# Routed experts of a decoder layer on one Trainium2 core: 79 blocks of 128 rows become 49 whole blocks and 23 blocks of two 64-row halves

## The chip, the core and the metric

The kernel runs on one core of a Trainium2 chip. A core has a matrix engine (PE, with its weight loads shown as PEld), a vector engine (DVE), a scalar engine (ACT), GpSimd (POOL) and a queue engine (SP) that only issues transfers. Each engine works through its own list of instructions in order, and the lists meet at semaphores. The metric is the device time of one execution in microseconds (us); lower is better.

## What is computed

The reference is one decoder layer on x of 16 x 128 tokens by 256: self-attention, cross-attention, and a mixture of experts. The change is in the mixture alone. For each of the 2048 tokens (h is the normalised row, 256 wide):

```python
probs = softmax(h @ router_w.T)                 # 16 experts
top_vals, top_idx = top_k(probs, 4)             # 4 experts per token, weights renormalised
g = h @ w_gate[e]; u = h @ w_up[e]              # 256 -> 176, for the chosen experts e
y = (silu(g) * u) @ w_down[e]                   # 176 -> 256
routed = sum over the 4 chosen e of weight * y
shared = silu(h @ sh_gate) * (h @ sh_up) @ sh_down   # 256 -> 704 -> 256, all tokens
out = x + routed + sigmoid(h @ sh_gate_w) * shared
```

Which tokens go to which expert is known only on the chip. 2048 tokens times 4 experts are 8192 rows of routed work.

## The kernel before, in words

`mixture` comes after the two attentions. Its stages overlap:

- **Shared expert, first half.** PE works through units of the shared expert (`hidden(u)`, then `down(u - 2)`), 12 units early (EARLY) and 12 after the routed experts. ACT takes each unit out of the accumulators, POOL multiplies (`product`) and makes the low part (`low_part`).
- **Routing tables, on DVE, beside the first half.** DVE finds the top four, PE counts per expert (`rank_sums`, L1537 and L1539), and DVE turns the counts into slots (L1372 to L1377). Each expert's rows are padded up to a multiple of 128, so that each block of 128 slots belongs to one expert. That needs at most 8192 / 128 + 15 = 79 blocks (NBLK), and the program always runs 79. DVE then builds one-hot rows (L1409, L1410), PE multiplies them into a table (L1549), and from it DVE makes `dest` and `token` (L1426, L1427): for each slot where its result goes, and which token it reads. `expert_i` (L1429 to L1432) holds the expert of each block. Nearly every DVE instruction here goes through the helper `then`, which makes the next one wait for its end.
- **Between the stages.** When `token` is there, POOL issues the first 6 gathers (AHEAD_G, L1174), and only behind them the `low_part` of the last early unit, on which PE's last `down` of this half waits. DVE waits for that `down`, adds the shared result (`shared_out(1)`, L1397), computes `share` (the weights of the four experts, L1436 and L1437), and then enters the routed loop.
- **Routed loop.** One block passes through: POOL gathers 128 rows (indirect DMA, L1174); PE transposes them (2 transposes, L1575); ACT copies out (L1276); PE multiplies by gate and up of the block's expert, read from `wx` at an index that a register holds (2 products of 128x352, L1583; the register is loaded by `value_load`, L1564); ACT takes silu (L1281); DVE multiplies (L1444); PE transposes the 176 columns as 2 times 88 (L1593); DVE copies out (L1449); PE multiplies by the down weights (2 products of 256 columns, L1602); ACT copies into `ys` (L1287); POOL scatters it to `slot_rows` in DRAM (L1208). In pass i of the loop, PE does the transposes of block i, gate and up of block i - 1, the second transposes of block i - 2 and down of block i - 3. Accumulators are doubled, rows in and out have a ring of 8 (RING).
- **After the loop.** SP waits until all results are in DRAM and reads them back in token order; DVE adds them up with `share` (L1457) while PE, ACT and POOL do the other 12 units of the shared expert.

Full fp32 products appear in the profile as two MATMUL records each, a transpose as one.

Of the kernel before, what the change touches and what calls it, by code (L numbers as in the profile page):

```python
# [16 lines left out]
I32 = mybir.dt.int32  # L17
# [31 lines left out]
NBLK = TOPK * TOK // P + NE - 1  # L49
# [918 lines left out]
def mixture(nc, io, g, out, tmp):  # L968
# [19 lines left out]
    sg = sb("silu_gate", [P, 2, TT])  # L988
    h = sb("h_full", [P, 2, TT])
    hhi = sb("h_hi", [P, 2, TT], F32R)  # L990
    hlo = sb("h_lo", [P, 2, TT], F32R)

# [27 lines left out]
    counts_i = sb("counts_i", [P, 2, NE], I32)  # L1020
    padded = sb("padded", [P, NE])
    ends = sb("ends", [P, NE])
    starts = sb("starts", [P, NE])
    where = sb("where", [P, TOPK, NB])
# [16 lines left out]
    passed = hot[0:1, 0:NBLK * NE].rearrange("p (n e) -> p n e", e=NE)  # L1041
    expert = sb("expert", [1, NBLK])
    expert_i = sb("expert_i", [1, NBLK], I32)
# [33 lines left out]
    y_used, x_final = sem("y_used"), sem("x_final")  # L1077

# [15 lines left out]
    with nc.Block() as block:  # L1094
# [201 lines left out]
        def _(dve):  # L1296
# [64 lines left out]
            for b in range(NB):  # L1361
# [10 lines left out]
            then(nc.vector.tensor_scalar(counts_i[:, 0, :], ranks[:, NB * NE:(NB + 1) * NE], float(P - 1), None, ALU.add))  # L1372
            then(nc.vector.tensor_scalar(counts_i[:, 1, :], counts_i[:, 0, :], 7, 7, ALU.arith_shift_right, ALU.logical_shift_left))
            then(nc.vector.tensor_copy(padded[:], counts_i[:, 1, :]))
            then(nc.vector.tensor_tensor_scan(ends[:], resets[:, 0, :], padded[:], 0.0, ALU.mult, ALU.add))
            then(nc.vector.tensor_tensor(starts[:], ends[:], padded[:], ALU.subtract))
            then(nc.vector.tensor_tensor(slot[:], ranks[:, 0:NB * NE].rearrange("p (b e) -> p b e", b=NB),  # L1377
                                         starts[:].unsqueeze(1).broadcast_to([P, NB, NE]), ALU.add))
# [25 lines left out]
            for grp in range(TOPK * NB // HC):  # L1404
# [9 lines left out]
                if grp == OUT_AT:  # L1414
# [14 lines left out]
            then(nc.vector.tensor_tensor(passed, slot_no[0:1, :].unsqueeze(2).broadcast_to([1, NBLK, NE]),  # L1429
                                         ends[0:1, :].unsqueeze(1).broadcast_to([1, NBLK, NE]), ALU.is_ge))  # L1430
# [3 lines left out]
            shared_out(1)  # L1434
            for j in range(TOPK):
                then(nc.vector.scalar_tensor_tensor(pick[:], nth[:], float(j + 1), comb[:, :, 0:NE], ALU.is_equal, ALU.mult))  # L1436
                then(nc.vector.tensor_reduce(share[:, j, :], pick[:], AX.X, ALU.add))  # L1437

            for i in range(1, NBLK + 2):
                n = i - 1  # L1440
# [24 lines left out]
        def _(pe):  # L1465
# [104 lines left out]
            for i in range(NBLK + 3):  # L1570
                if i < NBLK:
                    pe.wait_ge(x_in[i % RING], 16 * (i // RING + 1))
                    need(pe, xt_out, i - 1)
                    for k in range(KC):
                        last = nc.tensor.transpose(s1[:, i % 2, P * k:P * k + P], xg[:, i % RING, P * k:P * k + P], ident[:])  # L1575
# [103 lines left out]
```

## Time and profile before

| | us |
|---|---|
| runs of the kernel before | 766.01, 766.79, 777.44 (median 766.79) |
| the profiled execution | 777.36 |
| its span, first to last instruction | 775.6 |
| PE busy / DVE busy / POOL busy / ACT busy in the span | 690.1 / 401.6 / 361.9 / 301.7 |
| MATMUL of gate and up (L1583), busy | 108.4 |
| MATMUL of down (L1602), busy | 81.6 |

The profiled execution is one of the long ones: it lies 10.6 us above the median. PE is busy for 89% of the span, but a busy share says nothing of which stage ends where; the stages are read one by one from the timeline. A row of the timeline gives the start, the duration, the engine, the line, the operation and the operands, and in brackets how long the engine had been idle and what released it. "x4" joins four instructions that follow one another. MATMULs are pipelined: the start of the next one, not the end of this one, gives the pace.

### The profile page before, as it was taken

The numbers are of one execution on the slowest core, as the hardware profiler recorded it, in microseconds if no ns is written. First come the engines' busy times: TensorE is split into PE (matmuls) and PEld (weight loads), VectorE is DVE, ScalarE is ACT, GpSimd is POOL, SyncE is SP. The second block draws the span as 40 slices with busy tenths as digits, with TensorE's granted clock in tenths as the row PEclk, the third lists the DMA queues.
The fourth block names the chain that finished last, engine by engine and source line by source line (L and its number), as shares of the span: only waits on it lengthen the run. The fifth ranks groups of instructions, "written<-read, shape, count | busy, mean of one in ns | idle before, by whom it ended". The sixth has DMA issues, their size and how long they took to land. (4 is left out here: it accounts for less than half of the span.)

```text
span 775.6 us, 18766 instructions
## 1 busy us (share of the span) xinstructions
PE 690.1 (89%) x6935; PEld 532.7 (69%) x6935; DVE 401.6 (52%) x917; ACT 301.7 (39%) x676; POOL 361.9 (47%) x451
## 2 busy tenths in 40 slices
PE   4799999877999999999857979299999999999976
PEld 4667767546887887877732768267777777777855
DVE  3545645426365666656238799542222222221998
ACT  1445464331335444454417423023333333333422
POOL 2347653342112212220026645547777777775635
PEclk9969999986589999999858989789999999999987
DMA  7000000011111121111025960113333333333921
GB/s 200 14 9 12 10 11 12 13 18 26 29 20 32 29 37 27 31 32 21 3 80 190 254 146 1 41 56 102 107 101 107 100 106 103 103 102 118 348 99 34
DMA packets 49558, 55.88 MB, mean 72 GB/s; under 512 B 8462, under 2 KB 43776, under 8 KB 49472
## 3 DMA queue, kind: packets, MB, share of 16 engines
q1 hardware_dynamic: 39124, 33.16, 16.2%
q0 software_dynamic: 7584, 20.72, 8.3%
q8 instruction: 60, 0.98, 0.5%
q10 hardware_dynamic: 2764, 0.80, 0.5%
q14 instruction: 26, 0.21, 0.1%
HBM read 34.34 MB, written 14.55 MB: 63 GB/s over the span
## 5 line engine op out<-in xcount | busy, mean ns | idle before, releaser
L1583 PE MATMUL s<-wx,routed_out 128*128 x316 | 108.4, 466 | 1.0 <-ACT routed_out L1276 1.0
L1444 DVE TENSOR_TENSOR routed_out<-s,routed_out 128x176 f32<-128x176 f32 x79 | 27.0, 342 | 141.2 <-ACT routed_out L1281 141.1
L735 ACT ACTIVATE b_pt<-s 128x1024 f32<-128x1024 f32 x64 | 63.5, 1020 | 81.2 <-PE s L787 81.2
L1208 POOL DMA_INDIRECT slot_rows<-stage,dest x79 | 78.2, 990 | 34.3 <-issue 19.5
L1174 POOL DMA_INDIRECT routed_in<-normed_rows,token x79 | 77.9, 986 | 30.5 <-issue 18.7
L1602 PE MATMUL last<-wx,routed_out 88*128 x316 | 81.6, 380 | 0.6 <-DVE routed_out L1449 0.6
L717 DVE TENSOR_REDUCE b_mx<-s 128x8 f32<-128x1024 f32 x32 | 39.2, 1224 | 72.9 <-PE s L832 72.9
L1583 PEld LDWEIGHTS s<-wx,routed_out 128*128 128x128 f32 x316 | 54.4, 192 | 18.8 <-issue 2.2
L679 POOL TENSOR_TENSOR b_rot<-b_by_cos,b_by_sin 128x256 f32<-128x256 f32 x16 | 12.4, 775 | 98.5 <-DVE b_by_cos L704 90.7
L1602 PEld LDWEIGHTS last<-wx,routed_out 88*128 88x128 f32 x316 | 53.7, 190 | 5.5 <-issue 1.2
L1182 POOL TENSOR_TENSOR h_full<-h_full,silu_gate 128x512 f32<-128x512 f32 (+1 forms) x24 | 32.7, 1363 | 52.6 <-ACT h_full L1252 52.6
L1457 DVE SCALAR_TENSOR_TENSOR x_sb<-wx,share,x_sb 128x256 f32<-128x256 f32 x64 | 51.1, 816 | 11.8 <-DMA wx<-slot_rows 10.0
L1287 ACT COPY stage<-last 128x256 f32<-128x256 f32 x79 | 29.4, 372 | 61.5 <-PE last L1602 61.5
L1528 PE MATMUL s<-sd,h_hi 128*128 128x256 f32 (+1 forms) x96 | 31.2, 325 | 24.4 <-POOL h_lo L1170 19.0
L379 DVE TENSOR_REDUCE a_mx<-s 128x8 f32<-128x1024 f32 x16 | 19.6, 1225 | 64.2 <-PE s L523 64.2
L1281 ACT ACTIVATE routed_out<-s 128x176 f32<-128x176 f32 x79 | 25.1, 318 | 63.4 <-PE s L1583 63.4
L832 PE MATMUL s<-b_qk 8*128 8x128 f32 x1024 | 41.2, 301 | 5.2 <-ACT b_pt L735 4.1
L832 PEld LDWEIGHTS s<-b_qk 8*128 8x128 f32 x1024 | 35.5, 203 | 13.6 <-issue 13.6
L787 PE MATMUL s<-b_qk 9*128 9x128 f32 x1024 | 41.0, 301 | 1.7 <-ACT b_xcT L768 1.0
L787 PEld LDWEIGHTS s<-b_qk 9*128 9x128 f32 x1024 | 34.6, 202 | 8.9 <-issue 7.1
L1528 PEld LDWEIGHTS s<-sd,h_hi 128*128 128x128 f32 (+1 forms) x96 | 20.3, 211 | 28.5 <-POOL h_lo L1170 21.7
L718 DVE TENSOR_REDUCE b_mx<-s 128x8 f32<-128x1024 f32 x32 | 38.9, 1215 | 0.0
(277 smaller groups left out, 1591.4 us busy)
## 6 DMA issues: line engine op xcount, KB each, us to landing
wx<-slot_rows SPq DMA_DIRECT2D x16, 512.0 KB, 8.9
b_qk<-b_rot SPq DMA_DIRECT2D x128, 32.0 KB
wx<-in_w_gate SPq DMA_DIRECT2D x4, 528.0 KB
wx<-in_w_up SPq DMA_DIRECT2D x4, 528.0 KB
wx<-in_w_down SPq DMA_DIRECT2D x4, 528.0 KB
x_sb<-in_x SPq DMA_DIRECT2D x4, 512.0 KB, 5.9
normed_rows<-stage SPq DMA_DIRECT2D x4, 512.0 KB, 3.5
out<-x_sb SPq DMA_DIRECT2D x16, 128.0 KB, 1.8
```

Source lines behind the costliest of these rows:

```text
L717: nc.vector.tensor_reduce(rows[:, 0:2], s2[:, 0].rearrange("p a (n k) -> p a n k", n=4), AX.X, ALU.max).then_inc(max_done, 1)
L718: nc.vector.tensor_reduce(rows[:, 2:4], s1[:].rearrange("p a (n k) -> p a n k", n=4), AX.X, ALU.max).then_inc(max_done, 1)
L735: nc.scalar.activation(pt[:, c % 2, u].rearrange("p h q -> p (h q)"), s2[:, u].rearrange("p a n -> p (a n)"), ACT.Exp, scale=HD_B ** -0.5) ...
L787: last = nc.tensor.matmul(second_bank(i)[:, P * n:P * n + P], pair[:, 1, :], pair[:, 0, :], start=(n == 0), stop=(n == 3))
L832: last = nc.tensor.matmul(first_bank(i)[:, P * n:P * n + P], pair[:, 0, :], pair[:, 1, :], start=(n == 0), stop=(n == 3))
L1174: nc.gpsimd.indirect_dma_start(out=xg[:, n % RING, :], out_offset=None, in_=normed_rows[:, :], in_offset=bass.IndirectOffsetOnAxis(ap=toke ...
L1182: nc.gpsimd.tensor_tensor(h[0:r, u % 2, :], h[0:r, u % 2, :], sg[0:r, u % 2, :], ALU.mult).then_inc(h_done, 1)
L1208: nc.gpsimd.indirect_dma_start(out=slot_rows[:, :], out_offset=bass.IndirectOffsetOnAxis(ap=dest[:, n:n + 1].bitcast(U32), axis=0), in_=ys ...
L1457: last = nc.vector.scalar_tensor_tensor(x[:, b, :], yb[:, b, D * j:D * j + D], share[:, j, b:b + 1], x[:, b, :], ALU.mult, ALU.add)
L1528: nc.tensor.matmul(ps, hhi[0:r, u % 2, cols], sd[0:r, q, 0, :], start=(q == 0 and i % 2 == 0), stop=False)
L1583: last = nc.tensor.matmul(s2[:, n % 2, 0, 0:2 * FE], xT[:, n % 2, P * k:P * k + P], wx[:, bass.ds(e, 1), 2 * FE * k:2 * FE * k + 2 * FE].r ...
L1602: last = nc.tensor.matmul(last2[:, n % 2, 0:D], hT[0:FD, n % 2, P * k:P * k + P], wx[0:FD, bass.ds(e, 1), col:col + D].rearrange("p a n -> ...
```

## The change

The rows of an expert are now split. Its full multiples of 128 are laid out first, expert by expert. What is left over, under 128 rows for each expert, is padded to a multiple of 64 and laid out behind all full blocks. So at most 8192 + 16 x 63 slots are needed, which is 72 blocks. At least 49 of them are full blocks of one expert (NFULL) and run as before; the last 23 are treated as two halves of 64 rows with an expert each (46 halves, NHF).

- In a half block each product is two products in two column strips of the array: 64 columns of the stationary operand each, results on partitions 0 to 63 and 64 to 127, one expert's weights each. The transposes are written as ordinary fp32 products with the identity, in strips of 64 and 64 columns (L1630), and of 64 and 24 columns for the 88 columns of the second one (L1666).
- PE keeps one register for the first half's expert. The second half's weights are copied by DVE in each pass from `wx`, at an index that DVE loads itself, into fixed buffers: gate and up (128x704, L1493) one block ahead, down (88x512, L1479).
- DVE's slot arithmetic is longer (L1385 to L1402 for L1372 to L1377), and a second table `half_i` with the halves' experts is made after `shared_out(1)` and before `share` (L1460 to L1466).
- The one-hot rows are 72 instead of 79 wide. `silu_gate` and `h_full` share their memory with the copied weights.

```diff
-NBLK = TOPK * TOK // P + NE - 1
+HW = P // 2
+NBLK = -(-(TOPK * TOK + NE * (HW - 1)) // P)
+NFULL = -(-(TOPK * TOK - NE * (P - 1)) // P)
+NHF = 2 * (NBLK - NFULL)
...
+    room = sb("half_room", [P, 4 * TT])
+    sg, h = (room[:, 2 * TT * n:2 * TT * n + 2 * TT].rearrange("p (a t) -> p a t", a=2) for n in range(2))
...
+    gu_half = room[:, 0:2 * KC * 2 * FE].rearrange("p (a n) -> p a n", a=2)
+    d_half = stage[:, RING * D:RING * D + 2 * 2 * D].rearrange("p (a n) -> p a n", a=2)
...
-            then(nc.vector.tensor_scalar(counts_i[:, 0, :], ranks[:, NB * NE:(NB + 1) * NE], float(P - 1), None, ALU.add))
-            then(nc.vector.tensor_scalar(counts_i[:, 1, :], counts_i[:, 0, :], 7, 7, ALU.arith_shift_right, ALU.logical_shift_left))
-            then(nc.vector.tensor_copy(padded[:], counts_i[:, 1, :]))
-            then(nc.vector.tensor_tensor_scan(ends[:], resets[:, 0, :], padded[:], 0.0, ALU.mult, ALU.add))
-            then(nc.vector.tensor_tensor(starts[:], ends[:], padded[:], ALU.subtract))
-            then(nc.vector.tensor_tensor(slot[:], ranks[:, 0:NB * NE].rearrange("p (b e) -> p b e", b=NB),
-                                         starts[:].unsqueeze(1).broadcast_to([P, NB, NE]), ALU.add))
+            rps = ranks[:, 0:NB * NE].rearrange("p (b e) -> p b e", b=NB)
+            all_b = lambda a: a.unsqueeze(1).broadcast_to([P, NB, NE])
+            nc.vector.tensor_copy(counts_i[:, 0, :], ranks[:, NB * NE:(NB + 1) * NE])
+            then(nc.vector.tensor_scalar(counts_i[:, 1, :], ranks[:, NB * NE:(NB + 1) * NE], float(HW - 1), None, ALU.add))
+            nc.vector.tensor_scalar(counts_i[:, 2, :], counts_i[:, 0, :], 7, 7, ALU.arith_shift_right, ALU.logical_shift_left)
+            then(nc.vector.tensor_scalar(counts_i[:, 3, :], counts_i[:, 1, :], 6, 6, ALU.arith_shift_right, ALU.logical_shift_left))
+            then(nc.vector.tensor_copy(whole[:], counts_i[:, 2:4, :]))
+            nc.vector.tensor_tensor(pick[:], rps, all_b(whole[:, 0, :]), ALU.is_ge)
+            then(nc.vector.tensor_tensor_scan(bounds[:].rearrange("p w e -> p (w e)"), resets[:, 0:2, :].rearrange("p w e -> p (w e)"),
+                                              whole[:].rearrange("p w e -> p (w e)"), 0.0, ALU.mult, ALU.add))
+            nc.vector.tensor_tensor(starts[:], bounds[:, 0, :], whole[:, 0, :], ALU.subtract)
+            nc.vector.tensor_tensor(gaps[:, 0, :], bounds[:, 1, :], whole[:, 1, :], ALU.subtract)
+            then(nc.vector.tensor_tensor(gaps[:, 1, :], bounds[:, 1, :], bounds[:, 0, :], ALU.subtract))
+            nc.vector.tensor_tensor(slot[:], rps, all_b(starts[:]), ALU.add)
+            nc.vector.tensor_tensor(moved[:], starts[:], bounds[:, 0, :], ALU.add)
+            then(nc.vector.tensor_tensor(gaps[:, 0, :], gaps[:, 0, :], bounds[:, 0, NE - 1:NE].broadcast_to([P, NE]), ALU.add))
+            nc.vector.tensor_scalar(bounds[:, 1, :], gaps[:, 1, :], bounds[:, 0, NE - 1:NE], None, ALU.add)
+            then(nc.vector.tensor_tensor(moved[:], gaps[:, 0, :], moved[:], ALU.subtract))
+            then(nc.vector.tensor_tensor(pick[:], pick[:], all_b(moved[:]), ALU.mult))
+            then(nc.vector.tensor_tensor(slot[:], slot[:], pick[:], ALU.add))
...
-            then(nc.vector.tensor_tensor(passed, slot_no[0:1, :].unsqueeze(2).broadcast_to([1, NBLK, NE]),
-                                         ends[0:1, :].unsqueeze(1).broadcast_to([1, NBLK, NE]), ALU.is_ge))
+            then(nc.vector.tensor_tensor(passed, slot_no[0:1, 0:NFULL].unsqueeze(2).broadcast_to([1, NFULL, NE]),
+                                         bounds[0:1, 0, :].unsqueeze(1).broadcast_to([1, NFULL, NE]), ALU.is_ge))
...
+            for q in range(2):
+                last = nc.vector.tensor_scalar(half_no.rearrange("p (n q) -> p n q", q=2)[:, :, q], slot_no[0:1, NFULL:NBLK], float(HW * q), None, ALU.add)
+            then(last)
+            then(nc.vector.tensor_tensor(passed_h, half_no.unsqueeze(2).broadcast_to([1, NHF, 2 * NE]),
+                                         bounds[0:1].rearrange("p w e -> p (w e)").unsqueeze(1).broadcast_to([1, NHF, 2 * NE]), ALU.is_ge))
+            then(nc.vector.tensor_reduce(halves, passed_h, AX.X, ALU.add))
+            then(nc.vector.tensor_copy(half_i[:], halves))
+            nc.vector.tensor_scalar(half_i[:], half_i[:], NE - 1, None, ALU.bitwise_and).then_inc(index_ready, 1)
             for j in range(TOPK):
                 then(nc.vector.scalar_tensor_tensor(pick[:], nth[:], float(j + 1), comb[:, :, 0:NE], ALU.is_equal, ALU.mult))
                 then(nc.vector.tensor_reduce(share[:, j, :], pick[:], AX.X, ALU.add))
 
+            def second_half(n):
+                at = 2 * (n - NFULL) + 1
+                return nc.vector.value_load(half_i[0:1, at:at + 1], min_val=0, max_val=NE - 1)
+
...
             for i in range(1, NBLK + 2):
+                n = i - 2
+                if NFULL <= n:
+                    need(dve, y_done, n - 1)
+                    nc.vector.tensor_copy(d_half[0:FD, n % 2, :], wx[0:FD, bass.ds(second_half(n), 1), 4 * FE:WXW].rearrange("p a n -> p (a n)"))
...
+                n = i + 1
+                if NFULL <= n < NBLK:
+                    dve.wait_ge(gu_done, n - 1)
+                    nc.vector.tensor_copy(gu_half[:, n % 2, :], wx[:, bass.ds(second_half(n), 1), 0:4 * FE].rearrange("p a n -> p (a n)")).then_inc(gu_copied, 1)
...
+            def half_weights(i):
+                at = 2 * (i - NFULL)
+                return nc.tensor.value_load(half_i[0:1, at:at + 1], min_val=0, max_val=NE - 1)
+
+            def strips(n):
+                return [slice(a, min(a + HW, n)) for a in range(0, n, HW)]
...
                     for k in range(KC):
-                        last = nc.tensor.transpose(s1[:, i % 2, P * k:P * k + P], xg[:, i % RING, P * k:P * k + P], ident[:])
+                        if i < NFULL:
+                            last = nc.tensor.transpose(s1[:, i % 2, P * k:P * k + P], xg[:, i % RING, P * k:P * k + P], ident[:])
+                            continue
+                        for rows in strips(P):
+                            last = nc.tensor.matmul(s1[rows, i % 2, P * k:P * k + P], xg[:, i % RING, P * k + rows.start:P * k + rows.stop], ident[:],
+                                                    start=(k == 0), stop=(k == KC - 1))
...
-                    e = block_weights(n)
+                    if n == NFULL:
+                        pe.wait_ge(index_ready, 3)
+                    if n < NFULL:
+                        e = block_weights(n)
+                    else:
+                        pe.wait_ge(gu_copied, n - NFULL + 1)
+                        e = half_weights(n)
                     for k in range(KC):
+                        if n >= NFULL:
+                            for half, rows in enumerate(strips(P)):
+                                cols = slice(2 * FE * k, 2 * FE * k + 2 * FE)
+                                weights = wx[:, bass.ds(e, 1), cols].rearrange("p a n -> p (a n)") if half == 0 else gu_half[:, n % 2, cols]
+                                last = nc.tensor.matmul(s2[rows, n % 2, 0, 0:2 * FE], xT[:, n % 2, P * k + rows.start:P * k + rows.stop], weights,
+                                                        start=(k == 0), stop=(k == KC - 1))
+                            continue
...
                     for k in range(2):
-                        last = nc.tensor.transpose(s2[0:FD, n % 2, 1, P * k:P * k + P], hb[:, n % 2, FD * k:FD * k + FD], ident[:])
+                        if n < NFULL:
+                            last = nc.tensor.transpose(s2[0:FD, n % 2, 1, P * k:P * k + P], hb[:, n % 2, FD * k:FD * k + FD], ident[:])
+                            continue
+                        for rows in strips(FD):
+                            last = nc.tensor.matmul(s2[rows, n % 2, 1, P * k:P * k + P], hb[:, n % 2, FD * k + rows.start:FD * k + rows.stop], ident[:],
+                                                    start=(k == 0), stop=(k == 1))
...
+                        if n >= NFULL:
+                            for half, rows in enumerate(strips(P)):
+                                weights = wx[0:FD, bass.ds(e, 1), col:col + D].rearrange("p a n -> p (a n)") if half == 0 else d_half[0:FD, n % 2, D * k:D * k + D]
+                                last = nc.tensor.matmul(last2[rows, n % 2, 0:D], hT[0:FD, n % 2, P * k + rows.start:P * k + rows.stop], weights,
+                                                        start=(k == 0), stop=(k == 1))
+                            continue
```

The next listings are the instruction lists of an engine, in program order.

PE, one pass of the routed loop. Before, anywhere in the loop (`routed_in` holds the gathered rows, `wx` the weights, `s` and `last` are accumulators):

```order
L1575 MATMUL s<-ident,routed_in 128x128 x2
L1564 TENSOR_LOAD expert_i
L1564 ISA x2
L1583 ISA
L1583 MATMUL s<-wx,routed_out 128x352
L1583 ISA
L1583 MATMUL s<-wx,routed_out 128x352
L1593 MATMUL s<-ident,routed_out 88x128 x2
```

PE, the same part of a pass in the changed kernel, once half blocks have reached it (`half_room` holds the copied weights of the second half):

```order
L1630 MATMUL s<-ident,routed_in 64x128 x4
L1612 TENSOR_LOAD half_i
L1612 ISA x2
L1649 ISA
L1649 MATMUL s<-wx,routed_out 64x352
L1649 MATMUL s<-half_room,routed_out 64x352
L1649 ISA
L1649 MATMUL s<-wx,routed_out 64x352
L1649 MATMUL s<-half_room,routed_out 64x352
L1666 MATMUL s<-ident,routed_out 64x128
L1666 MATMUL s<-ident,routed_out 24x128
L1666 MATMUL s<-ident,routed_out 64x128
```

Every product and transpose has become two, side by side, and the strips of L1666 are of unequal width.

DVE, one pass with half blocks in the changed kernel; before, a pass holds only the third and fourth kind of row (L1444 and L1449 there):

```order
L1473 TENSOR_LOAD half_i
L1473 ISA x2
L1479 ISA
L1479 COPY stage<-wx 88x512
L1484 TENSOR_TENSOR routed_out<-s,routed_out 128x176
L1489 COPY routed_out<-s 88x256
L1473 TENSOR_LOAD half_i
L1473 ISA x2
L1493 ISA
L1493 COPY half_room<-wx 128x704
```

Two register loads and two copies are new in each pass.

DVE, between the shared expert's first half and the routed loop. In the changed kernel:

```order
L1421 SCALAR_TENSOR_TENSOR x_sb<-s,red,x_sb 128x256 x4
L1460 TENSOR_SCALAR rest<-slot_no 1x23 x2
L1462 TENSOR_TENSOR stage<-rest,bounds 1x1472
L1464 TENSOR_REDUCE rest<-stage 1x46
L1465 CAST half_i<-rest 1x46
L1466 TENSOR_SCALAR half_i<-half_i 1x46
L1468 SCALAR_TENSOR_TENSOR pick<-nth,comb 128x256
```

The five kinds of row from L1460 to L1466 are new between the addition of the shared result and `share`, and everything behind them on DVE, the routed loop too, comes later in its list.

## Rows read from the trace of the kernel before

**Rows 1.** Busy time of the engines in three stretches; PEclk is the granted clock.

```profile
core 0: us, PE busy (x) PEld busy (x) DVE busy (x) ACT busy (x) POOL busy (x), PEclk, DMA share, GB/s
503.70:511.80 8.10, 7.05 (x23) 5.33 (x24) 4.85 (x12) 1.06 (x3) 3.81 (x4) 0.50 0.22 65
511.80:708.00 196.20, 195.60 (x937) 144.46 (x936) 53.03 (x159) 75.13 (x233) 143.46 (x146) 1.00 0.31 99
```

**Rows 2.** Timeline of PE, one pass of the routed loop (start, duration).

```profile
600.81 0.38 PE L1575 MATMUL s<-ident,routed_in 128*128 128x128 f32 x2
601.03 1.35 PE L1583 MATMUL s<-wx,routed_out 128*128 x4
602.22 0.38 PE L1593 MATMUL s<-ident,routed_out 128*88 128x128 f32 x2
602.43 1.03 PE L1602 MATMUL last<-wx,routed_out 88*128 x4
603.30 0.38 PE L1575 MATMUL s<-ident,routed_in 128*128 128x128 f32 x2
```

**Rows 3.** Timeline of PE in the attentions: products in four column strips of 32.

```profile
65.31 1.07 PE L497 MATMUL last<-a_pt,a_v 128*32 128x256 f32 x16
66.32 0.66 PE L533 MATMUL last<-ident,wide 128*128 128x128 f32 x4
...
249.82 0.95 PE L810 MATMUL last<-b_pt,b_v 128*32 128x128 f32 x28
```

**Rows 4.** Timeline of DVE and POOL in the routed loop.

```profile
599.16 0.99 POOL L1208 DMA_INDIRECT slot_rows<-stage,dest  x1 [0.30 <-ACT stage L1287]
600.27 0.34 DVE L1444 TENSOR_TENSOR routed_out<-s,routed_out 128x176 f32<-128x176 f32 x1 [1.82 <-ACT routed_out L1281]
600.53 0.41 DVE L1449 COPY routed_out<-s 88x256 f32<-88x256 f32 x1
601.74 0.99 POOL L1208 DMA_INDIRECT slot_rows<-stage,dest  x1 [0.30 <-ACT stage L1287]
```

**Rows 5.** Register loads on PE's sequencer: nanoseconds min/median/max, first and last start.

```profile
L1564 PEldq TENSOR_LOAD <-expert_i x158: 295/303/557, 507.8 to 706.7; - x158
L1564 PEldq FUSED_REGOPS  x158: 151/151/165, 508.3 to 707.0; - x158
```

**Rows 6.** Timeline of DVE, the slot arithmetic.

```profile
442.44 0.17 DVE L1372 TENSOR_SCALAR counts_i<-last 128x16 int32<-128x16 f32 x1 [3.43 <-PE last L1539]
442.65 0.61 DVE L1373 TENSOR_SCALAR counts_i<-counts_i 128x16 int32<-128x16 int32 x1
443.29 1.22 DVE L1374 CAST padded<-counts_i 128x16 f32<-128x16 int32 x1
...
444.98 0.42 DVE L1377 TENSOR_TENSOR slot<-last,starts 128x256 f32<-128x256 f32 x1
445.44 0.42 DVE L1380 SCALAR_TENSOR_TENSOR pick<-nth,slot 128x256 f32<-128x256 f32 x1
```

**Rows 7.** Timeline of DVE and POOL from the token table on.

```profile
493.39 0.20 DVE L1427 TENSOR_SCALAR token<-dest 128x79 int32<-128x79 int32 x1
...
493.90 2.18 POOL L1174 DMA_INDIRECT routed_in<-normed_rows,token  x1 [5.69 <-DVE token L1427]
```

**Rows 8.** Timeline of DVE and PE at the start of the routed loop.

```profile
495.00 1.46 DVE L1431 TENSOR_REDUCE expert<-stage 1x79 f32<-1x1264 bf16 x1
...
506.67 1.66 DVE L1397 SCALAR_TENSOR_TENSOR x_sb<-s,red,x_sb 128x256 f32<-128x256 f32 x4 [9.99 <-PE s L1530]
...
512.02 0.34 DVE L1444 TENSOR_TENSOR routed_out<-s,routed_out 128x176 f32<-128x176 f32 x1
...
512.91 0.38 PE L1593 MATMUL s<-ident,routed_out 128*88 128x128 f32 x2
```

**Rows 9.** DVE, two kinds of instruction over the whole span: nanoseconds min/median/max.

```profile
L417 DVE COPY wide<-trig x32: 217/220/224, 43.6 to 105.9; 128x128 f32<-128x128 f32 x32
L1457 DVE SCALAR_TENSOR_TENSOR x_sb<-wx,share,x_sb x64: 474/485/2724, 716.3 to 770.2; 128x256 f32<-128x256 f32 x64
```

More of the change, by code:

```diff
@@ L987, in mixture @@
     stage = sb("stage", [P, 3584])
-    sg = sb("silu_gate", [P, 2, TT])
-    h = sb("h_full", [P, 2, TT])
+    room = sb("half_room", [P, 4 * TT])
+    sg, h = (room[:, 2 * TT * n:2 * TT * n + 2 * TT].rearrange("p (a t) -> p a t", a=2) for n in range(2))
     hhi = sb("h_hi", [P, 2, TT], F32R)
     hlo = sb("h_lo", [P, 2, TT], F32R)
+    gu_half = room[:, 0:2 * KC * 2 * FE].rearrange("p (a n) -> p a n", a=2)
+    d_half = stage[:, RING * D:RING * D + 2 * 2 * D].rearrange("p (a n) -> p a n", a=2)
     xn = stage[:, 0:2 * BT * D].rearrange("p (a i d) -> p a i d", a=2, i=BT)
@@ L1019, in mixture @@
     counts = sb("counts", [P, NE])
-    counts_i = sb("counts_i", [P, 2, NE], I32)
-    padded = sb("padded", [P, NE])
-    ends = sb("ends", [P, NE])
+    counts_i = sb("counts_i", [P, 4, NE], I32)
+    whole = sb("whole", [P, 2, NE])
+    bounds = sb("bounds", [P, 2, NE])
     starts = sb("starts", [P, NE])
+    gaps = sb("gaps", [P, 2, NE])
+    moved = sb("moved", [P, NE])
     where = sb("where", [P, TOPK, NB])
@@ L1040, in mixture @@
     slot_no = sb("slot_no", [P, NBLK])
-    passed = hot[0:1, 0:NBLK * NE].rearrange("p (n e) -> p n e", e=NE)
-    expert = sb("expert", [1, NBLK])
-    expert_i = sb("expert_i", [1, NBLK], I32)
+    passed = hot[0:1, 0:NFULL * NE].rearrange("p (n e) -> p n e", e=NE)
+    passed_h = hot[0:1, 0:NHF * 2 * NE].rearrange("p (n e) -> p n e", e=2 * NE)
+    expert = sb("expert", [1, NFULL])
+    expert_i = sb("expert_i", [1, NFULL], I32)
+    half_no, halves = (rest[0:1].rearrange("p b e -> p (b e)")[:, a:a + NHF] for a in (0, NHF))
+    half_i = sb("half_i", [1, NHF], I32)
     with ExitStack() as first_half:
@@ L1077, in mixture @@
     y_used, x_final = sem("y_used"), sem("x_final")
+    gu_copied = sem("e_gu_copied")
     def packed(u):
@@ L1598, in _ @@
                     need(pe, y_out, n - 1)
-                    e = block_weights(n)
+                    if n < NFULL:
+                        e = block_weights(n)
+                    else:
+                        e = half_weights(n)
                     for k in range(2):
                         col = 4 * FE + D * k
+                        if n >= NFULL:
[4 more added lines that the diff above has]
+                            continue
                         last = nc.tensor.matmul(last2[:, n % 2, 0:D], hT[0:FD, n % 2, P * k:P * k + P], wx[0:FD, bass.ds(e, 1), col:col + D].rearrange("p a n -> p (a n)"),
```

## The prediction

> **What bounds the kernel now.** I read the stretches first [rows 1]. From 511.8 to 708.0 us PE is busy for 195.6 of 196.2 us at clock 1.00, its upper level of 2.4 GHz: the routed loop is bound by PE, and nothing else is. Then I read one pass in PE's timeline [rows 2]. From one first transpose to the next, 600.81 to 603.30, it takes 2.49 us: 0.22 for the transposes, 1.19 for gate and up, 0.21 for the second transposes, 0.87 for down. 79 passes make 196.7 us. Next the engines beside it [rows 4]: POOL needs 2.58 us for a gather and a scatter (599.16 to 601.74), a little more than PE, but it starts six gathers ahead, so it doesn't stop PE; DVE has 0.34 + 0.41 us of work in a pass. Last I read what comes before the loop, because the loop can't start earlier than its tables. DVE is busy without a gap from the counts at 442.44 [rows 6] to the tokens at 493.39, POOL's first gather waits for the tokens and starts at 493.90 [rows 7], and PE works again at 503.7 [rows 1]. So whatever is added to DVE in front of the tokens is added to the time. The same holds at the loop's start [rows 8]: DVE is released by PE at 506.67, works through to 512.02 and only then does the first product of the loop, which PE needs for its second transposes at 512.91.
>
> **The change, part by part.**
>
> *Fewer blocks, dearer blocks (on the path).* 30 of the old passes go: 30 x 2.49 = 74.7 us. 23 half passes come. Each product in a half pass has the same moving width as before (352 or 256 columns) but stands twice, in two strips. What two strips cost is shown by the attentions [rows 3]: sixteen records of 256 moving columns in four strips are done in 66.32 - 65.31 = 1.01 us, where four of the same width over the full array take 0.87 [rows 2]. So the strips run side by side; and twenty-eight records of 128 columns in strips last 0.95 us, of which the last one's own 0.27 is latency: 0.11 for each round of four, as a transpose over the full array takes [rows 2]. I therefore take two strips for the price of one: gate and up 1.19, down 0.87. The transposes do get dearer, since they are full fp32 products now, two records where there was one: 0.43 instead of 0.22 and 0.43 instead of 0.21. A half pass is 0.43 + 1.19 + 0.43 + 0.87 = 2.92 us, and 23 of them 67.1 us. **Together -7.6 us.** The change takes out 9% of the blocks and gives most of it back in the transposes.
>
> *A change of array form.* In rows 3 four rounds of 0.215 would be 0.86, and the next full product starts after 1.01: going from strips to the full array costs up to 0.15 us. In the three passes in which whole and half blocks are mixed there are two such changes each: 6 x 0.15 = **+0.9**. Bounds: 0, and the rival below.
>
> *Slot arithmetic (on the path).* Before, 442.44 to 445.44 = 3.00 us, of which about 1.4 is waiting: the second instruction lasted 0.61 and the third 1.22, where their like take some 0.2 [rows 6]. Without that it is 1.6. After: 17 instructions for 6. Four are 256 wide; the one with a wait behind it costs 0.46 (444.98 to 445.44), the ones without about 0.35; thirteen small ones cost 0.21 with a wait (442.44 to 442.65), and about half of that where nothing waits. By that, 2 x 0.46 + 2 x 0.35 + 7 x 0.21 + 6 x 0.11 = 3.8, so +2.2; the one-hot rows, 7 columns narrower, may give 0.1 back. **+2.1**, bounds 1.0 and 4.5, since each small one may run into an instruction of POOL as those two did.
>
> *The table of halves (on the path).* Between 506.67 and 512.02 DVE now also makes `half_i`: two passes over 1x1472. 1x1264 took 1.46 [rows 8], so 1472 takes about 1.68; twice 1.7, and four small ones 0.7: 4.1 us. Of this 512.91 - (512.02 + 0.34) = 0.55 is slack. **+3.6**, bounds 2.5 and 4.1. PE stands still for it, with gate and up of the first two blocks done. The table of whole blocks shrinks from 1264 to 784, but at 495 us DVE has 9.99 us of idle time behind it: nothing.
>
> *The clock.* PE restarts at 503.7 and is still at 0.50 (1.2 GHz) until 511.8 [rows 1]. A stall of 3.6 us now follows. If the clock is low after it, PE does half as much until it rises. Between nothing and 8.1 / 2 = 4.05; I take **+1.7**, since the stall is short.
>
> *Beside the path.* The copies on DVE: 128 columns of fp32 take 217 ns [rows 9], 256 take 410 [rows 4], so about 1 ns a column: 704 columns 0.85, 512 columns 0.65. Two register loads: 0.30 + 0.15 us each on PE's sequencer [rows 5], 0.9 in all. 0.34 + 0.41 + 0.85 + 0.65 = 2.25 us of a 2.92 us pass if the loads run beside the copies, as they do on PE. PE needs each copy a pass later than DVE makes it. Cost nothing; what covers it is 0.7 us in each pass. PE's sequencer loads two registers as before. POOL has 14 transfers fewer, and in a pass of 2.92 us it is ahead. What follows the loop is shifted and not changed.
>
> Sum: -7.6 + 0.9 + 2.1 + 3.6 + 1.7 = **+0.7 us**. The profiled execution took 777.36 us, so 778.1 for its like; that one lies 10.6 above the median of 766.79, which nothing in the change touches, so against the median I say 767.5.
>
> **The rivals.**
>
> *Strips of unequal width don't run side by side (slower).* The second transposes alternate strips of 64 and 24 columns (L1666), a mix that no row of before has. If a strip of another width waits for the one before, each of four costs two records of 0.11 and a change of form of 0.15: 4 x 0.37 = 1.5 instead of 0.43, or +1.05 x 23 = +24 us: 791. It is slower than before by over 2% if the wait is more than 0.6 us a pass. For it: the 0.15 us at the change of form. Against: in rows 3 strips hold independent work. 0.11. The Trainium skill, "TensorEngine Tiling (Array Packing)", Key Properties, says that changing the tiling mode, not just the tile, drains the engine; that would be this rival, if 64 and 24 columns count as two modes, which no row here shows.
>
> *Strips don't help at all.* Every half pass costs double, 5.8 us: +67, 834. Rows 3 speak against it. 0.03.
>
> *DVE becomes the bound.* If the register loads don't run beside the copies, a pass is 2.25 + 0.9 + gaps = 3.3 us: 0.38 x 23 = +9: 776. 0.13.
>
> *DVE's copies and POOL's transfers block each other.* L1457, which reads two operands from SBUF, takes 0.48 us alone and up to 2.7 [rows 9] while POOL computes, so the two engines do share something. If POOL can't build a transfer during a copy, its pass is 2.58 + 0.85 + 0.65 = 4.1 us, 1.2 more than PE's; 23 passes make 27 us, of which its lead of three blocks covers 8: +19, 786. If only half of the copy blocks, 3.3 us, and the lead covers it. 0.12, half of it slow. The Trainium skill, "SBUF — State Buffer", in "SBUF: two separate sides", says that fp32 copies within SBUF on DVE keep GpSimd from writing the descriptors of its transfers. No row of before has such a copy beside a transfer.
>
> *The start costs less* (table or stall partly hidden, clock not low): -4: 763. 0.11.
>
> **Numbers.** My forecast, 762 to 774: 0.50. 2% of 766.8 is 15.3 us, about what a measurement of this kernel can tell from no change. Slower by over 2% (above 782.1) are the first rival, the second and half of the fourth, 0.20, less a little for sizes that stay under it: 0.18. Faster by over 2% would need -15 us, twice what the blocks give at best: 0.02. The range takes in the forecast, the third, fifth and the mild half of the fourth, and reaches to the unequal strips at a smaller price: 760 to 787.
>
> **What the profile after would show.** A half pass on PE of 2.92 us (L1649 1.19 us, L1666 0.43). L1666 over 0.8 us: the first rival. PE idle behind DVE or DVE without idle time in the half passes: the third. POOL's indirect transfers above 1.0 us and PE waiting on them: the fourth. The tokens some 51 + 2 us after the counts; PE idle for 3 to 4 us in front of the first second transposes, waiting for DVE; the rise of the clock after that. Wrong altogether would be a half pass far from 2.92 us, or a stage after the loop that changes its length.

## The result, and the profile after

The changed kernel takes 790.79 us (median of 4 runs, 789.44 to 794.9); the kernel before, run beside it, 770.48 (4 runs, 766.01 to 777.44). The ratio is 1.0289 with a 95% interval of 1.0229 to 1.0349: **2.9% slower**, where the forecast was no change (767.5 us) and the range ended at 787. A time here is the median of all runs, while a ratio and its interval come from the runs that no spell of lower clock lengthened, so that it can differ a little from the quotient of two medians (1.026 here).

The profiled execution took 794.9 us (span 793.1), that of before 777.36 (span 775.6). The stretches that answer to [rows 1] (busy time of each engine; PEclk is the granted clock):

```profile
core 0: us, PE busy (x) PEld busy (x) DVE busy (x) ACT busy (x) POOL busy (x), PEclk, DMA share, GB/s
503.70:511.80 8.10, 7.06 (x23) 5.23 (x24) 5.28 (x9) 1.26 (x4) 5.07 (x4) 0.50 0.21 58
511.80:516.00 4.20, 1.45 (x4) 0.53 (x2) 3.89 (x12) 0.49 (x2) 0.00 (x0) 0.91 0.03 13
516.00:519.00 3.00, 2.79 (x7) 1.83 (x8) 0.73 (x3) 0.37 (x1) 0.00 (x0) 0.50 0.00 0
519.00:722.00 203.00, 203.00 (x1267) 135.17 (x1266) 69.84 (x183) 68.78 (x207) 128.29 (x131) 1.00 0.26 85
```

Two things are new. From 511.8 to 516.0 PE is idle for 2.75 of 4.20 us, and then comes a second stretch at clock 0.50 (1.2 GHz, the lower level). From 519 to 722 PE is busy for every microsecond at the upper level (2.4 GHz): the loop is bound by PE as before, and no engine and no transfer holds it up. So what got longer is PE's own work. One half pass in PE's timeline (start, duration; records that run side by side have a row each):

```profile
658.49 0.61 PE L1630 MATMUL s<-ident,routed_in 128*64 128x128 f32 x8
658.93 0.46 PE L1649 MATMUL s<-wx,routed_out 128*64 x1
658.94 0.46 PE L1649 MATMUL s<-half_room,routed_out 128*64 128x352 f32 x1
...
659.82 0.46 PE L1649 MATMUL s<-wx,routed_out 128*64 x1
...
660.12 1.40 PE L1666 MATMUL s<-ident,routed_out 128*64 128x128 f32 x8
661.45 0.43 PE L1682 MATMUL last<-wx,routed_out 88*64 x1
661.45 0.43 PE L1682 MATMUL last<-stage,routed_out 88*64 88x256 f32 x1
...
662.36 0.61 PE L1630 MATMUL s<-ident,routed_in 128*64 128x128 f32 x8
```

From start to start: first transposes 658.49 to 658.93 = 0.44 (forecast 0.43), gate and up 1.19 (1.19), **second transposes 660.12 to 661.45 = 1.33 (0.43)**, down 661.45 to 662.36 = 0.91 (0.87). The half pass is 3.87 us instead of 2.92. The two products at 658.93 and 658.94 belong to the two strips and start 0.01 apart, so strips of 64 and 64 do run side by side. The transposes of L1630 and L1666 are eight records each, of the same 128 moving columns; they differ in the strips' widths, 64 and 64 there, 64 and 24 here. PE's weight loads show the steps:

```profile
663.99 0.14 PEld L1666 LDWEIGHTS s<-ident,routed_out 128*64 128x64 f32 x1 [0.16 <-issue]
664.29 0.12 PEld L1666 LDWEIGHTS s<-ident,routed_out 128*24 128x24 f32 x2 [0.17 <-issue]
664.62 0.19 PEld L1666 LDWEIGHTS s<-ident,routed_out 128*64 128x64 f32 x2 [0.20 <-issue]
664.99 0.12 PEld L1666 LDWEIGHTS s<-ident,routed_out 128*24 128x24 f32 x2 [0.17 <-issue]
665.31 0.13 PEld L1682 LDWEIGHTS last<-wx,routed_out 88*64 88x64 f32 x1 [0.20 <-issue]
```

At each change of width PE's loads stop for 0.17 to 0.20 us, with nothing to wait for ("issue"). (The 0.16 in front of the first row is no change of width: even64 below, whose strips are all 64 wide, has one of 0.15 at the same place, behind gate and up, and none from there to the down product.) That is the first rival of the prediction. It is read here, not yet shown: the experiments do that.

**Where the 17.5 us between the two spans went.** I cut both traces at the same events: the counts, the token table, the loop's first transpose, its first second transpose (before 512.91, after 516.21), the last product of the loop, the end.

| stretch | before | after | change |
|---|---|---|---|
| start to counts (attentions) | 442.4 | 439.4 | -3.0 |
| counts to tokens | 50.95 | 54.20 | +3.25 |
| tokens to first transposes of the loop | 13.17 | 12.64 | -0.5 |
| to the first second transposes | 6.34 | 9.93 | +3.6 |
| to the loop's last product | 195.72 | 211.39 | +15.7 |
| to the end | 66.95 | 65.54 | -1.4 |

The first row is not the change's: in the eleven profiles of this study the counts come at 430 to 442 us, whatever the kernel, and the runs of one kernel differ by about as much. From the counts on they agree closely: counts to tokens takes 53.7 to 54.2 us in all ten kernels with the new slot arithmetic. Over all that follows the counts, before takes 333.2 us and after 353.7, +20.5, as the medians have it (+20.3).

### The profile page after: what moved, and what is told of

It is laid out like the page before. It is cut to its first block, busy times and chain, and to the rows that moved or that the text cites. A ratio compares the mean times of both kernels' runs of the same rounds, so it can differ in the third digit from the quotient of the medians.

```text
span 793.1 us, 19584 instructions
## 1 busy us (share of the span) xinstructions
PE 702.9 (89%) x7311; PEld 525.5 (66%) x7311; DVE 427.1 (54%) x966; ACT 296.9 (37%) x655; POOL 347.6 (44%) x437
## 4 chain that ended last, share of the span: by engine, by line
PE 31%; DVE 13%; issue 2%; POOL 2%; ACT 1%; DMA 1%; POOLq 0%; ACTq 0%; SPq 0%; DVEq 0%
PE s L1652 7%; DVE x_sb L1501 6%; PE last L1685 5%; PE s L1666 4%; PE s L1649 3%; PE last L1682 3%; PE s L1663 1%; PE s L1630 1%; PE s L1627 1%; DVE x_sb L1421 1%; POOL routed_in L1185 1%; DVE stage L1433 1%; DVE stage L1434 1%; DVE pick L1404 1%; PE s L1525 1%
## 5 line engine op out<-in xcount | busy, mean ns | idle before, releaser
L1219 POOL DMA_INDIRECT slot_rows<-stage,dest x72 | 71.2, 989 | 68.0 <-ACT stage L1298 55.5
L1185 POOL DMA_INDIRECT routed_in<-normed_rows,token x72 | 71.8, 998 | 29.6 <-issue 19.2
L1484 DVE TENSOR_TENSOR routed_out<-s,routed_out 128x176 f32<-128x176 f32 x72 | 24.5, 342 | 105.3 <-ACT routed_out L1292 105.2
L1652 PE MATMUL s<-wx,routed_out 128*128 x196 | 69.2, 477 | 1.0 <-ACT routed_out L1287 1.0
L1298 ACT COPY stage<-last 128x256 f32<-128x256 f32 x72 | 26.8, 373 | 82.3 <-PE last L1682 43.4
L1193 POOL TENSOR_TENSOR half_room<-half_room 128x512 f32<-128x512 f32 (+1 forms) x24 | 31.7, 1319 | 54.4 <-ACT half_room L1263 54.4
L1685 PE MATMUL last<-wx,routed_out 88*128 x196 | 50.5, 380 | 0.0
L1652 PEld LDWEIGHTS s<-wx,routed_out 128*128 128x128 f32 x196 | 34.7, 197 | 13.2 <-issue 3.4
L813 PE MATMUL last<-b_pt,b_v 128*32 128x128 f32 x1024 | 38.0, 294 | 0.5 <-issue 0.5
L1287 ACT COPY routed_out<-s 128x256 f32<-128x256 f32 x72 | 27.1, 376 | 26.3 <-PE s L1627 24.0
```

The lines of the kernel that those rows point to most:

```text
L813: last = nc.tensor.matmul(acc[VW * n:VW * n + VW, P * i:P * i + P], v[:, b % 2, i, u, n, :], pt[:, u, i // 2, 4 * (i % 2) + n, :], start=( ...
L1185: nc.gpsimd.indirect_dma_start(out=xg[:, n % RING, :], out_offset=None, in_=normed_rows[:, :], in_offset=bass.IndirectOffsetOnAxis(ap=toke ...
L1219: nc.gpsimd.indirect_dma_start(out=slot_rows[:, :], out_offset=bass.IndirectOffsetOnAxis(ap=dest[:, n:n + 1].bitcast(U32), axis=0), in_=ys ...
L1652: last = nc.tensor.matmul(s2[:, n % 2, 0, 0:2 * FE], xT[:, n % 2, P * k:P * k + P], wx[:, bass.ds(e, 1), 2 * FE * k:2 * FE * k + 2 * FE].r ...
L1685: last = nc.tensor.matmul(last2[:, n % 2, 0:D], hT[0:FD, n % 2, P * k:P * k + P], wx[0:FD, bass.ds(e, 1), col:col + D].rearrange("p a n -> ...
```

## The experiments

All ran the whole program. Each ratio is to the kernel before on the same chip.

**even64: strips of equal width.** Columns 88 to 127 of `hb` are zeroed once, and the second strip of the second transposes is 64 wide.

```diff
             shared_out(1)
+            then(nc.vector.memset(hb[:, :, FE:FD + 2 * HW], 0.0))
...
-                        for rows in strips(FD):
+                        for rows in strips(P):
```

> The changed kernel, with both strips of the second transposes 64 columns wide (0 to 63 and 64 to 127, of which 40 are padding that nobody reads; DVE clears it once). Theory A (strips of unequal width wait for each other, 0.20 us at each change of width): L1667 takes 0.43 instead of 1.33 us, a half pass 2.95 instead of 3.87 us, the time falls by 23 x 0.9 = 21 us, from 791 to 770. Rival B (the pass is long because DVE or the register loads take that long, and PE waits inside the transposes): the pass stays above 3.5 us and the time above 783. Rival C (fp32 transposes as full products are slow in strips at any width): L1667 stays at 1.3 us.

Measured: 776.45 us (10 runs) against 774.62 (19 runs), ratio 1.0006 [0.9964, 1.0048]. (The 770 expected went with a kernel before at 770.5.) PE's timeline of even64, the last product of gate and up to the first of down:

```profile
659.66 0.46 PE L1650 MATMUL s<-wx,routed_out 128*64 x1
659.66 0.46 PE L1650 MATMUL s<-half_room,routed_out 128*64 128x352 f32 x1
659.95 0.61 PE L1667 MATMUL s<-ident,routed_out 128*64 128x128 f32 x8
660.39 0.38 PE L1683 MATMUL last<-wx,routed_out 88*64 x1
```

Eight records as in the changed kernel, in 0.44 us instead of 1.33. The half pass is 2.92 us. One edit of the strips' width takes back the whole loss, though each second strip now loads 40 columns more. Rivals B (the pass stays above 3.5 us) and C (1.3 us at any width) are out.

**w56 and w32: which widths count as unequal.** The second strip is 56 or 32 columns wide (one run each).

```diff
-                        for rows in strips(FD):
+                        for rows in strips(HW + 56):   # w56; w32: HW + 32
```

> The changed kernel with strips of 64 and 56 columns in the second transposes. Theory A1 (what counts is the width class of 32, 64 or 128 columns that a strip falls into): as fast as 64 and 64, L1667 0.43 us, 770 us. Theory A2 (what counts is the exact number of columns): as slow as 64 and 24, L1667 1.3 us, 791 us.

> The changed kernel with strips of 64 and 32 columns in the second transposes. Theory A (unequal widths wait for each other, whether or not a strip is filled): L1667 1.3 us and 791 us, as with 64 and 24. If it is instead the part-filled strip of 24 that costs: 0.43 us and 770 us.

Measured: w56 777.8 us with a half pass of 2.92; w32 793.64 with one of 3.88. A single run says little by its time, but the stages repeat well from the counts on: there w56 takes 334.3 us, as even64 does, and w32 355.3 (the changed kernel 353.7). PE's timeline of w56, then of w32:

```profile
661.39 0.61 PE L1667 MATMUL s<-ident,routed_out 128*64 128x128 f32 x8
661.84 0.38 PE L1683 MATMUL last<-stage,routed_out 88*64 88x256 f32 x1
```

```profile
662.87 1.42 PE L1667 MATMUL s<-ident,routed_out 128*64 128x128 f32 x8
664.22 0.43 PE L1683 MATMUL last<-stage,routed_out 88*64 88x256 f32 x1
```

64 and 56 columns run side by side, 64 and 32 don't. So it is neither that a strip isn't full (32 is) nor that two widths differ at all (56 and 64 do). I read it as two forms of the array, one for narrow strips and one for wide: 24 and 32 don't go with 64, 56 does. Where between 32 and 56 the border lies, and whether 24 goes with 32, no run shows. The Trainium skill, "TensorEngine Tiling (Array Packing)", Tiling Modes, lists tiles of 128, 64 and 32 columns and none between; this agrees, if a tile takes the smallest that holds it.

**grouped: the price of one change of width.** The order 64, 24, 64, 24 becomes 64, 64, 24, 24 (one run).

```diff
-                    for k in range(2):
-                        ...
-                        for rows in strips(FD):
+                    for rows in (strips(FD) if n >= NFULL else []):
+                        for k in range(2):
```

> The changed kernel with its strips of 64 and 24 columns in another order: both products of the 64-column strip, then both of the 24-column strip, so the width changes twice in a pass and not four times. Theory A (a change of width costs 0.20 us, the last record of the old width to the first of the new, and strips of unequal width never overlap): 2 x 0.20 + 6 x 0.11 = 1.06 us for the second transposes in place of 1.33, the half pass 3.60 in place of 3.87 us, 785 us. If the waiting is per strip and not per change of width: 1.33 and 3.87 again. If unequal strips overlap once they are not interleaved: 0.43 to 0.65 us.

```profile
662.64 1.15 PE L1665 MATMUL s<-ident,routed_out 128*64 128x128 f32 x8
663.72 0.43 PE L1681 MATMUL last<-wx,routed_out 88*64 x1
```

Measured: 783.22 us, half pass 3.61, second transposes 1.08. Eight records of 0.11 are 0.87 us when none overlap; the rest is 0.21 for two changes of width. In the changed kernel there are four (64 to 24, back, to 24, back for the down product): 1.33 - 0.87 = 0.46. That is about 0.11 each. So of the 0.89 us that the second transposes lose against even64, half is the side-by-side that is gone (0.87 - 0.44 = 0.43) and half the four changes (0.46); grouping gives back 3.87 - 3.61 = 0.26, and from the counts on 347.7 us instead of 353.7, which is 23 times that.

**plain2: strips left for the full array.** The second transposes of a half block become plain ones over 128 x 88, two records instead of eight, at the price of going from strips to the full array and back.

```diff
-                        if n < NFULL:
+                        if True:
```

> The changed kernel with the second transposes of half blocks as in whole blocks, two plain transposes of 128x88, between products in strips. Theory A: two changes of array form per pass in place of four changes of width: 0.21 us for the transposes and 0.1 to 0.2 for each change, 0.4 to 0.6 instead of 1.33; a half pass 3.0 to 3.1 us, time 771 to 774. Rival B: no change, 791.

Measured: 776.1 us (10 runs), ratio 1.0005 [0.9947, 1.0063]; half pass 2.99.

```profile
661.29 0.42 PE L1663 MATMUL s<-ident,routed_out 128*88 128x128 f32 x2
661.65 0.43 PE L1682 MATMUL last<-stage,routed_out 88*64 88x256 f32 x1
```

A plain transpose moves both strips at once: 0.36 us with one change of form in it, where even64's takes 0.44, and the other change is in the products beside it. So the second transposes needed no strips at all.

**nocopy: are the copies free?** In even64, both copies of weights on DVE and their register loads are left out; the second halves multiply stale weights.

```diff
-                    nc.vector.tensor_copy(d_half[...], wx[...])
+                    pass
...
-                    nc.vector.tensor_copy(gu_half[...], wx[...]).then_inc(gu_copied, 1)
+                    nc.vector.tensor_copy(gu_half[0:1, n % 2, 0:16], gu_half[0:1, n % 2, 0:16]).then_inc(gu_copied, 1)
```

> even64 without DVE's copies of the second half's weights and without their register loads (the second halves meet stale weights). Theory: the copies are hidden, since DVE has 0.7 us to spare in each half pass and PE needs them a pass later: same time as even64 within 1 us, half pass 2.95 us in both. Rival D (DVE's copies hold up DVE, or POOL's transfers, and with them PE): 3 to 9 us faster than even64.

Measured: 770.98 us (10 runs), ratio 0.9985 [0.9942, 1.0028], against even64's 1.0006: the intervals overlap. The half pass is 2.92 in both. Its loop is 2.1 us shorter than even64's; after the wait at its start nocopy's clock is low for 3.1 us, even64's for 6.2, and 3.1 us less at half speed are 1.5. So the copies cost PE at most the other 0.6 us in 23 passes. They do lengthen POOL's transfers. Gathers in 640 to 690 us, nanoseconds min/median/max, even64 and nocopy:

```profile
L1185 POOL DMA_INDIRECT routed_in<-normed_rows,token x15: 966/1132/1324, 639.4 to 678.4; - x15
```

```profile
L1185 POOL DMA_INDIRECT routed_in<-normed_rows,token x16: 970/970/979, 639.1 to 680.6; - x16
```

1.13 instead of 0.97 us, at most 0.35 more. PE doesn't wait for POOL in either. The fourth rival's mechanism is there, at far less than the 1.5 us a pass that it gave, and covered. The Trainium skill, "SBUF — State Buffer", "SBUF: two separate sides", says that such copies lock GpSimd out of its descriptors; the trace agrees in part. In even64 a gather with a copy over its first 0.33 us took 1.17 us (656.46), and one with a copy from 0.33 to 0.75 us after its start took 0.97 (659.23): it matters where in the transfer the copy falls. In the changed kernel nearly all gathers fall between the copies (one from 656.90 to 657.88, copies at 655.58 and 658.42), and they stay at 970 (median).

**whole72: what the two halves cost.** All 72 blocks are run whole and the copies go; the rows of the last 23 meet one expert only, so this leaves out the second expert.

```diff
+                i = min(i, NFULL - 1)
...
-                        if i < NFULL:
+                        if True:
```

> The changed kernel with its slot arithmetic and both tables, but all 72 blocks run as whole blocks (so the rows of the last 23 meet only one expert each) and no copies of weights on DVE. It prices the rest of the change: 7 passes fewer of 2.49 us are -17.4, the arithmetic +3.3, the table of halves +3.6, gathers -0.5: 770.5 - 11 = 759.5 us. If the start costs nothing beyond that the time is 758 to 761; if the stall at the start also holds the clock down for long, 763.

Measured: 762.5 us (10 runs), ratio 0.9859 [0.9806, 0.9912]. The loop takes 179.5 us, even64's 192.1: the halves cost 12.6 us (23 x 0.43 = 10 for the dearer passes; 1.5 is the clock, low for 3.1 us after the wait instead of 6.2; about 1 is the three passes in which whole and half blocks are mixed). Seven blocks fewer with no halves at all, but with both tables still made, give only 1.4%.

**early and early_plain12: a version to keep.** On even64, the table of halves is made ahead of `shared_out(1)`, where DVE waits for PE (10.47 us before 506.38 in the changed kernel).

```diff
-            shared_out(1)
             for q in range(2):
                 ...
             nc.vector.tensor_scalar(half_i[:], half_i[:], NE - 1, None, ALU.bitwise_and).then_inc(index_ready, 1)
+            shared_out(1)
```

> even64, with the table of halves made before the shared result is added, in DVE's idle 10 us, instead of behind it. Theory A (the table stands in the path at the loop's start): PE no longer waits 3.0 us for DVE before the first second transposes, and the time is 3 to 5 us below even64, 766: between 0 and 1% under the kernel before. Rival (the wait is covered again by the clock or by the gathers): same as even64.

> The changed kernel with both transposes of half blocks as plain transposes (no fp32 products with the identity) and the table of halves made early. Per half pass 2.49 us of work and four changes of array form of 0.10 to 0.20 us: 2.9 to 3.3 us. Time 765 to 774 against 766 for the table early with strips of 64 and 64: I expect it to be 0 to 8 us slower than that, if changes cost 0.2, and 1 us faster if they cost 0.1.

Measured: early 767.92 us (12 runs) against 773.63 (35 runs), ratio 0.9929 [0.9885, 0.9972]: 0.7% faster than the kernel before, a small gain whose interval stays below 1. Its stretches at the loop's start, and then those of even64:

```profile
489.00:505.00 16.00, 7.38 (x23) 5.51 (x24) 8.94 (x17) 1.30 (x4) 10.17 (x10) 0.50 0.28 82
505.00:509.00 4.00, 4.00 (x18) 2.71 (x17) 1.65 (x6) 1.14 (x4) 0.00 (x0) 0.96 0.00 0
509.00:513.00 4.00, 4.00 (x20) 2.80 (x19) 0.76 (x3) 1.61 (x5) 2.46 (x3) 1.00 0.14 44
```

```profile
489.00:506.00 17.00, 7.66 (x24) 5.68 (x25) 6.26 (x12) 1.43 (x4) 10.51 (x11) 0.51 0.27 77
506.00:510.00 4.00, 1.10 (x4) 0.35 (x2) 3.69 (x11) 0.32 (x1) 0.00 (x0) 0.93 0.00 0
510.00:517.00 7.00, 6.70 (x18) 4.55 (x19) 1.49 (x5) 1.42 (x4) 0.13 (x1) 0.54 0.00 0
```

early loses the idle stretch (first transposes to first second transposes 6.66 us instead of 10.15) and with it the second low clock (loop 189.4 us instead of 192.1). From the counts on it takes 328.7 us, 5.6 less than even64; 3 to 5 were expected. In early_plain12 both transposes are plain as well: 769.41 us (12 runs), ratio 0.9991 [0.9955, 1.0026], half pass 3.07. Four changes between strips and the full array cost 3.07 - 2.49 = 0.58 us, 0.145 each, since its products and transposes otherwise take what those of a whole pass take. That is 0.15 us a pass more than strips of 64 and 64 cost, and from the counts on 332.2 us against early's 328.7.

## Why the prediction was wrong, point by point

**The step that failed** is the second half of "The transposes do get dearer ... 0.43 instead of 0.22 and 0.43 instead of 0.21". It took the transposes of L1666 at the price of those of L1630, though one has strips of 64 and 64 and the other of 64 and 24. [Rows 3] has four strips of 32, all equal, and nothing of before has unequal ones; I carried its 0.11 a round over. Measured: 0.43 and 1.33. With even64's half pass of 2.924 the blocks would have given 30 x 2.49 - 23 x 2.924 = -7.4 us (forecast -7.6); with 3.868 they gave +14.3. That difference, 21.7 us, is larger than the whole result. The first rival said just this, with 1.5 us for the transposes and 791 us for the time; it had a chance of 0.11. It had the mechanism; that its 791 meets the measured 790.79 so closely is luck, since it was +24 on 767.5 and the measured difference is +20.3 on 770.5. My argument against it ("in rows 3 strips hold independent work") spoke of equal strips only, so it was no evidence on what the rival was about. The range should have reached to 791 for the same reason: an operation that the trace doesn't show had its upper bound left out.

**Forms of the array**, +0.9 for six changes at up to 0.15: early_plain12 has 0.145 for one, and even64's three mixed passes last 3.05, 2.99 and 3.27 us where their parts give 2.71, 2.71 and 2.92, +1.0 together. Right in size.

**Slot arithmetic**, +2.1 (1.0 to 4.5): measured +3.25 from the counts to the tokens, by another way than thought. DVE at the slots (start, duration), answering to [rows 6]:

```profile
439.44 0.17 DVE L1385 CAST counts_i<-last 128x16 int32<-128x16 f32 x1 [3.36 <-PE last L1583]
...
440.37 1.16 DVE L1389 CAST whole<-counts_i 128x32 f32<-128x32 int32 x1
...
444.42 1.45 DVE L1404 SCALAR_TENSOR_TENSOR pick<-nth,slot 128x256 f32<-128x256 f32 x1
...
447.78 2.79 DVE L1404 SCALAR_TENSOR_TENSOR pick<-nth,slot 128x256 f32<-128x256 f32 x1
```

And POOL beside it:

```profile
444.30 1.29 POOL L1193 TENSOR_TENSOR half_room<-half_room 128x512 f32<-128x512 f32 x1 [2.81 <-ACT half_room L1263]
445.55 1.46 POOL L1181 TENSOR_TENSOR h_lo<-half_room,h_hi 128x512 fp32r<-128x512 f32 x1
447.76 1.28 POOL L1193 TENSOR_TENSOR half_room<-half_room 64x512 f32<-64x512 f32 x1 [0.75 <-ACT half_room L1263]
449.00 1.28 POOL L1181 TENSOR_TENSOR h_lo<-half_room,h_hi 128x512 fp32r<-128x512 f32 x1
```

The arithmetic itself grew by 4.98 - 3.00 = +2.0, as said. Of the picks behind it, which read two operands, two now start within 0.12 us of an instruction of POOL and end 0.28 us after POOL's last one: 1.45 and 2.79 instead of 0.42 [rows 6]. Up to the one-hot rows it takes 11.0 us instead of 6.1. From there to the tokens it takes 3.7 us less, but not because the rows are 72 wide: from one of these instructions to the next it is 0.16 us (median) in both traces. The first one-hot row before, and after:

```profile
451.51 2.13 DVE L1409 TENSOR_SCALAR stage<-iota_b,row_of 128x128 bf16<-128x128 bf16 x1
```

```profile
455.42 0.25 DVE L1433 TENSOR_SCALAR stage<-iota_b,row_of 128x128 bf16<-128x128 bf16 x1
```

Before, eleven instructions of this stretch ran beside POOL's and took 1.3 to 2.5 us; after, nine took 0.9 to 2.5. The collisions with POOL have moved from the rows to the picks, and 4.9 - 3.7 = 1.2 us is what that leaves. The narrower rows gave nothing that the trace can tell, where I had 0.1; the 1.2 us are a matter of when POOL works, and the bound of 4.5 had room for them.

**Table of halves**, +3.6 (2.5 to 4.1): measured 9.93 - 6.34 = 3.59. DVE and PE at the loop's start, answering to [rows 8]:

```profile
506.38 1.66 DVE L1421 SCALAR_TENSOR_TENSOR x_sb<-s,red,x_sb 128x256 f32<-128x256 f32 x4 [10.47 <-PE s L1574]
...
508.36 1.68 DVE L1462 TENSOR_TENSOR stage<-rest,bounds 1x1472 bf16<-1x1472 f32 x1
510.07 1.67 DVE L1464 TENSOR_REDUCE rest<-stage 1x46 f32<-1x1472 bf16 x1
...
515.72 0.59 DVE L1484 TENSOR_TENSOR routed_out<-s,routed_out 128x176 f32<-128x176 f32 x2
```

```profile
516.21 0.63 PE L1663 MATMUL s<-ident,routed_out 128*88 128x128 f32 x2 [2.96 <-DVE routed_out L1484]
```

The two passes take 1.68 and 1.67, and PE waits 2.96 us. **The clock**, +1.7: after the wait it is 0.50 for 3.0 us (516 to 519), about 1.5. Both right, the clock in part by luck: in the eight kernels with this wait the clock stayed low for 3.1 us after it in five and for 6.2 to 6.3 in three (even64, w56, w32), which costs 1.6 us more. early shows that table and wait could have been had for nothing, since DVE was idle for 10.47 us just ahead.

**Beside the path.** The copies, answering to [rows 9], over the whole span:

```profile
L1493 DVE COPY half_room<-wx x23: 526/527/752, 633.4 to 716.5; 128x704 f32 x23
L1479 DVE COPY stage<-wx x23: 422/423/426, 639.8 to 724.8; 88x512 f32 x23
```

0.53 and 0.42 us instead of 0.85 and 0.65. My price of 1 ns a column was too high for the large ones. DVE waits 0.3 to 0.8 us before each of its four instructions in a half pass, and PE never for DVE there: the third rival is out, as are the second and the fifth. Cost nothing: right. **After the loop**, unchanged: 65.54 us against 66.95; the stage differs by 1.4 us that I don't explain, and it takes 65.2 to 68.2 in the other nine kernels.

With the one term replaced (+14.3 for -7.6), the sum of the prediction is +0.7 + 21.9 = +22.6; measured from the counts on +20.5. Without the failure (even64) it was +1.1 and ratio 1.0006.

## What to carry to other kernels

When a step packs products into column strips, look at the widths one after another in PE's order: a strip of 64 columns and one of 24 or 32 didn't overlap here and paid for each change, and padding the narrow one with zero columns (or using the full array) cost less. An operation that the trace doesn't show must keep its upper bound in the range, however clean the neighbour from which its price was taken. And a small table belongs where its engine waits anyway, not behind the wait.

## What the runs showed of the hardware

- Two column strips of 64 and 64 or 64 and 56 columns run side by side (eight fp32 records of 128 moving columns in 0.44 us); 64 with 24 or 32 run one after another and take 1.33 to 1.35 us. Widths between 33 and 55 beside 64 were not tried, nor 24 beside 32.
- A change between strips of 64 and of 24 columns costs about 0.11 us beside the records themselves (changed kernel, grouped).
- A change between two strips and the full array costs 0.145 us (early_plain12, mean of four in a pass).
- An fp32 copy within SBUF on DVE took 0.527 us for 704 columns and 0.423 for 512, 0.75 and 0.83 ns a column, where 128 columns took 1.7 [rows 9].
- POOL's gather took 1.13 instead of 0.97 us (median) with such copies beside it (even64, nocopy); with a copy from 0.33 to 0.75 us after its start one stayed at 0.97.
- A DVE instruction on 128x256 fp32 with two operands that met POOL's tensor_tensor took 1.45 and 2.79 instead of 0.42 us and ended 0.28 us after POOL's (after).
- A wait of PE of 3 us was followed by 3.1 us at 1.2 GHz in five kernels and 6.2 to 6.3 in three, and without the wait there was none (early, early_plain12).
